# Five repeated group iterations of a fused transformer block, written out instead of looped

## What was changed

The loop on the engines becomes a Python loop: each engine's program holds the body five times, one copy behind the other, and each semaphore wait and each address holds a constant in place of a value worked out from the loop's register. The steps, their order, the tiles and the transfers are the same. In `iterate`, which every engine's program calls:

```diff
-            with eng.Fori(2, GROUPS - 1) as i:
-                before, after = eng.snap(i - 1), eng.snap(i + 1)
+            for i in range(2, GROUPS - 1):
                 for name in TIMELINE:
-                    step(name, {"c": before, "d": before, "n": after}.get(name[0], i))
+                    step(name, {"c": i - 1, "d": i - 1, "n": i + 1}.get(name[0], i))
```

## What the kernel has to compute

```python
x = x + xattn(layernorm(x), ctx, Wq, Wkv_expand, Wout)      # 16 heads, causal mask
x = x + attn(layernorm(x), ...)                             # the block below
x = x + moe(layernorm(x), gate_w, w_gate, w_up, w_down)     # top 8 of 64, F = 256, 256 slots each

def attn(x, ...):
    xn = rmsnorm(x, ln1_w)
    q, k, v, g = xn @ Wq, xn @ Wk * scaling, xn @ Wv, xn @ Wg + bg
    gk = log_sigmoid(xn @ Wkg1 @ Wkg2 + bkg2) / 16
    # per step: S = S * exp(gk) + k v^T;  o = q S
    o = silu(g) * normalize_per_head(o)
    x = x + o @ Wo
    xn2 = rmsnorm(x, ln2_w)
    return x + silu(xn2 @ W1) * (xn2 @ W3) @ W2             # hidden 1408, in 11 chunks of 128
```

## The kernel as it stood

| what | value |
|---|---|
| median of 3 runs | 1771.12 us (1768.4 to 1775.54) |
| the profiled execution | 1769.04 us, span 1767.2 us |
| TensorE matmul busy | 1554.3 us, 88% of the span |
| VectorE, ScalarE, GpSimd busy | 1094.0, 647.4, 627.3 us |
| 251.7 to 869.4 us, from the loop's first scores to those of group 7 | 617.7 us, of it TensorE 580.65 busy |
| instructions in the profile | 29428 |

### Profiler output for the unedited kernel

One profiled execution on the slowest core, in us unless ns is written; L12 is line 12 of the kernel. 1 busy time (PEld: TensorE's weight loads), 2 busy tenths in 40 slices (PEclk: granted clock), 3 DMA queues, 4 the chain that ended last, 5 costly groups with the idle time before them and its releaser, 6 DMA issues. The chain is left out here.

```text
span 1767.2 us, 29428 instructions
## 1 busy us (share of the span) xinstructions
PE 1554.3 (88%) x11040; PEld 1308.9 (74%) x11040; DVE 1094.0 (62%) x2341; ACT 647.4 (37%) x1056; POOL 627.3 (35%) x474
## 2 busy tenths in 40 slices
PE   4888989989989989999899870999999999899995
PEld 3466867867877767768678760998888888888885
DVE  4447564764655556465646452887777777777773
ACT  2333442233133223313321210555555555555542
POOL 5010000500501402204004035456666666566564
PEclk8889999989999999999999885999999999999998
DMA  6206544534533544453444562898999999999984
GB/s 250 92 31 226 224 158 167 168 109 169 183 138 116 200 141 150 144 203 124 165 157 159 205 239 84 238 269 251 257 270 261 262 262 261 243 259 264 271 240 72
DMA packets 89116, 339.46 MB, mean 192 GB/s; under 512 B 14208, under 2 KB 15632, under 8 KB 69264
## 3 DMA queue, kind: packets, MB, share of 16 engines
q1 hardware_dynamic: 56208, 270.32, 44.1%
q0 software_dynamic: 32768, 67.26, 17.3%
HBM read 276.98 MB, written 60.56 MB: 191 GB/s over the span
## 5 line engine op out<-in xcount | busy, mean ns | idle before, releaser
L588 POOL DMA_INDIRECT out<-e_y,table x128 | 234.5, 1832 | 227.1 <-issue 201.1
L353 PE MATMUL bank<-e_xt_hi,e_gu_hi 128*128 128x256 f32 x1024 | 295.7, 289 | 1.6 <-DVE e_xt_lo L1416 1.6
L355 PE MATMUL bank<-e_xt_hi,e_gu_lo 128*128 128x256 f32 x1024 | 291.1, 284 | 0.0
L354 PE MATMUL bank<-e_xt_lo,e_gu_hi 128*128 128x256 f32 x1024 | 291.0, 284 | 0.0
L520 POOL TENSOR_TENSOR rstd<-var_e,const 128x2 f32<-128x2 f32 (+1 forms) x40 | 63.5, 1592 | 489.3 <-DVE var_e L1193 340.1
L557 POOL DMA_INDIRECT slots_d<-payload,slot_i x128 | 127.5, 996 | 273.6 <-DVE tok L1377 139.7
L353 PE MATMUL bank<-normed_hi,cring 128*128 128x256 f32 x704 | 206.3, 293 | 11.6 <-DVE normed_lo L1297 6.7
L354 PE MATMUL bank<-normed_lo,cring 128*128 128x256 f32 x704 | 202.0, 287 | 0.0
L355 PE MATMUL bank<-normed_hi,cring 128*128 128x256 f32 x704 | 201.5, 286 | 0.0
L353 PEld LDWEIGHTS bank<-e_xt_hi,e_gu_hi 128*128 128x128 f32 x1024 | 197.6, 193 | 1.8 <-issue 1.8
L354 PEld LDWEIGHTS bank<-e_xt_lo,e_gu_hi 128*128 128x128 f32 x1024 | 197.8, 193 | 0.0
(11 more groups left out here) (187 smaller groups left out, 3055.0 us busy)
## 6 DMA issues: line engine op xcount, KB each, us to landing
cring<-cw_split SPq DMA_DIRECT2D x77, 1024.0 KB, 5.0
e_w<-in_ew SPq DMA_DIRECT2D x64, 1024.0 KB, 5.7
cring<-cw_split SPq DMA_DIRECT2D x77, 512.0 KB, 5.3
e_w<-in_ew SPq DMA_DIRECT2D x64, 512.0 KB, 6.0
cw_split<-cring SPq DMA_DIRECT2D x11, 1024.0 KB, 4.9
cw_raw<-in_cw SPq DMA_DIRECT2D x11, 512.0 KB, 7.3
cw_split<-cring SPq DMA_DIRECT2D x11, 512.0 KB, 3.9
out<-resid SPq DMA_DIRECT2D x9, 512.0 KB, 2.9
```

The source lines that it names most:

```text
L353: eng.matmul(out_, w_hi, m_hi, start=start, stop=False)
L354: eng.matmul(out_, w_hi, m_lo, start=False, stop=False)
L355: return eng.matmul(out_, w_lo, m_hi, start=False, stop=stop)
L588: eng.indirect_dma_start(out, bass.IndirectOffsetOnAxis(ap=table[:, e * HALVES + h, 0:1].bitcast(u32), axis=0), e_y[e % 2][:, h, :], None, ...
```

## Measured

New time over old: 0.9936, so faster.

The written-out kernel takes 1761.14 us (median), the kernel before, timed beside it, 1773.33 us: a ratio of 0.9936, 95% interval 0.991 to 0.9962. The profiled executions have spans of 1763.5 and 1767.2 us.

A forecast was written before the change was run, and what follows sets the result against it. TensorE was taken to set the pace through the five repeated groups. Of 4.3 us certain idle at the loop's top and some 10 us possible from pass pace, it took 5 us: 1771 - 5 = 1766 us, between 1757 and 1779.

The forecast's parts named there:

- the certain part of the gain: At the loop's top, ahead of TensorE's first scores: "issue" idle of 4.3 us in three waits, taken as saved.
- waits for data were taken as fixed: In the five repeated groups: nearly all TensorE idle waits for data, such as the pair tile (9.7 us); every dependency stays.
- The comparison with the written-out group: First scores to gate's copy: loop pass 44.2 us, written-out last group 44.9, so no quicker pace without the loop.
- the last pass look quick: Top to top: last pass 121.7 us against mean 123.8; all passes at its pace would save some 10 us.
- Register arithmetic hides: Ahead of each wait in the loop: most register arithmetic should already hide behind running matmuls.
- the longer program: Code fetch for four added copies: some 50 more packets, 20 holding TensorE 1.5 us each, giving 1796 us; slower had chance 0.14.

## Looking back

### Why the prediction was right in its range and wrong in its main step

The forecast was a small gain, 5 us, with no change beyond half a per cent as the likeliest case. The kernel became faster by 0.64% (interval 0.38 to 0.90%), some 11 us, and the profiles show 7.75 us of it in the looped passes themselves, which lies within the interval (about 7 to 16 us); where the rest lies is not shown. So the time fell inside the stated range, with an outcome (faster by over half a per cent) that had a chance of 0.26, and not for the reason given: of the 5 us, 4.3 were idle that was worth nothing, so that the range still held the time is luck.

**The main cause.** At each of the four jumps back VectorE stood still for about 2.3 us ahead of the first instruction of the new pass. That instruction begins the softmax, behind which VectorE makes the split h that TensorE waits for. With VectorE alone written out the kernel took 0.9942 of the time (0.992 to 0.9964), the whole gain; with every other engine written out and VectorE looped, 1.0014 (0.9993 to 1.0035), none. The profiles say the same pass by pass: from the top of a pass to TensorE's first use of the pair tile, the tile of probabilities that VectorE makes and turns, it took 19.26 to 19.42 us in all eight profiled passes behind a jump of VectorE's (four in the kernel before, four with every other engine written out), and 16.66 to 17.04 in all others.

**The wrong step: whose stall it was.** The forecast took the idle that the profile names "issue" ahead of TensorE's first scores, 4.3 us, as the certain part of the gain. It was worth nothing: the kernel in which every engine but VectorE was written out no longer had it and saved no time, and the kernel in which VectorE alone was written out kept TensorE's loop, still had 3.2 us of it, and lost at most 0.3 us a pass by it. TensorE's stall ended ahead of a wait for VectorE, which took it up. Without TensorE's stall but with VectorE's the profiled passes even took 124.63 to 126.11 us against 123.20 to 123.25 with both, at a lower mean clock (0.96 to 0.97 against 0.99); why is not shown.

**The step behind it: waits for data were taken as fixed.** The forecast held nearly all the other idle to be data waits that the change leaves alone. But TensorE's wait for the low half of h, 11.4 us in five passes, was in the main VectorE's stall seen from TensorE; it fell to 3.6 us.

**The comparison with the written-out group misled.** From the first scores to the gate's copy a looped pass took 44.2 us and group 7, written out, 44.9, which was read as no quicker pace without the loop. For the register arithmetic that reading held, for the jump it did not. Two things hid the jump's cost. The stretch began behind TensorE's own 1.5 us stall, so that of the 2.5 us by which a looped pass comes later to the pair tile (19.33 us from its top, against 16.81 in group 7) only 0.9 showed. And group 7 paid 1.6 us more from the pair tile to the gate's copy (883.52 to 914.30 against 762.79 to 791.98), at a granted clock of 0.81 over the first 9 us against 1.00; this more than offset the 0.9. The same cut made the last pass look quick: 121.7 us from scores to scores begins behind a stall of TensorE's and ends without one, and cut ahead of the jump that pass takes 123.25, as the two ahead of it do (123.20, 123.23).

**What held.** Register arithmetic hides: with five loops of one pass each, which keep all of it and take out the jumps alone, the passes took 610.17 us against 609.93. And the longer program was no burden: the fear was some 50 more packets of code, and the two queues of code brought 89 and 43 packets after, 89 and 51 before.

**What was given back.** Without the stall 10.7 us came off the tops of the five passes, but the rest of them grew by 2.9 us, since TensorE's clock now falls in the long matmul run behind the pair tile (0.81 of the full clock over 9 us) in four passes of five. Before, it did so in the first two passes, and in the other three it fell ahead of that run, while TensorE still had to wait for the pair tile.

**What the stall is made of stays open.** That the taken jump makes it is shown; that the engine waits for code there is not. The Trainium skill (Runtime: NRT & Kernel Launch, "Instruction fetch mechanics") says that a taken branch to a target outside the window of code at hand forces a fetch before execution can go on. The trace fits that: 2.28 us on VectorE with the jump, no idle without it. But no row here ties a code packet to the gap. The Trainium skill (Advanced Engine Details and Errata, "Control Flow Timing") puts a compare-and-branch at about 108 ns; the stall measured at this loop's top is some 20 times as long, and the measured one is what counts here.

### What to carry to other kernels

Look for a loop's cost on every engine, not only on the busiest: read the idle ahead of the first instruction of a pass in each engine's timeline, and ask which engine's first result the others wait for next. An idle named "issue" on the bottleneck is no gain if a wait for another engine follows close behind, and a wait for data may be another engine's stall. When only one engine's jump is on the path, writing out that engine alone buys the whole gain (here 0.9942 with VectorE's program alone).

### What the runs showed of the hardware that I had not expected

A jump back holds VectorE for 2.28 to 2.38 us and TensorE for 0 to 1.5 us in the kernel before: TensorE's stall ahead of its first scores shows at three of four jumps (4.3 us), VectorE's at all four. A loop of one pass, with its counter and its compare, costs nothing that can be measured. And a fall of the clock costs more or less by where it comes: in the three passes of before in which TensorE stalled as well as VectorE the clock was back ahead of the long matmul run, whose first part, up to the next wait for data, took 61.32 us in the first of them; in the second pass of the kernel after, with the fall inside that run, it took 62.86.
